# Latent attention: causal selection and block sums on GpSimd, maxima transposed one step later

### Which function is being tuned?

```python
latent_bll = jnp.einsum('bld,dc->blc', x_bld, Wkv_down)
k_blhd = jnp.einsum('blc,chk->blhk', latent_bll, Wk_up)
v_blhd = jnp.einsum('blc,chk->blhk', latent_bll, Wv_up)
attn = jnp.einsum('bqhd,bkhd->bhqk', q_blhd, k_blhd) / jnp.sqrt(jnp.asarray(HD, dtype=x_bld.dtype))
mask = (jnp.arange(l)[None, :] <= jnp.arange(l)[:, None])[None, None]
attn = jax.nn.softmax(jnp.where(mask, attn, neg_inf), axis=-1)
y_blhd = jnp.einsum('bhqk,bkhd->bqhd', attn, v_blhd)
```

### What does the change do?

The causal mask leaves the scores: instead of a mask matmul in each, GpSimd sets the upper triangle of each diagonal block of `prob` to zero after the exponential (`affine_select`). GpSimd also adds the four blocks of `prob` into `acc`, so that the sums are made once a step, in `sums`, from the first 128 columns of block 0 and from `acc`; `prob` gets a second buffer. The maxima of the first two query blocks are made for both heads at once (six jobs for eight), and their transpose is made one step later, as the third job of that step; its row DMA is issued ahead of the loads. The values alone are copied from `pY`, the reciprocals read the sums in PSUM, and the store goes from GpSimd's queue to ScalarE's, two steps later.

```diff
-        prob = r.sb("b_prob", [P, TT, 2, S], F32)
-        y = [r.sb(f"b_y_{k}", [P, 2, S], F32) for k in range(2)]
+        prob = [r.sb(f"b_prob_{k}", [P, TT, 2, S], F32) for k in range(2)]
+        acc = [r.sb(f"b_acc_{k}", [P, 2, S - P], F32) for k in range(2)]
+        y = [r.sb(f"b_y_{k}", [P, S], F32) for k in range(2)]
         rec = [r.sb(f"b_rec_{k}", [P, S], F32) for k in range(2)]
...
+        MAXIMA = [("both", t) for t in range(2)] + [("one", t, h) for t in range(2, TT) for h in range(2)]
+        TURN = ("turn",)
+        TURN_AT = 2
+        OPENING = [(0, job) for job in MAXIMA + [TURN]] + [(1, job) for job in MAXIMA]
+
+        def step_jobs(follow):
+
+            jobs = list(MAXIMA) if follow >= 2 else []
+            if follow >= 1:
+                jobs.insert(min(TURN_AT, len(jobs)), TURN)
+            return jobs
+
...
-            def row(it, k):
-                sp.wait_ge(mT_ready, it + 1)
+            def row(k):
                 sp.dma_start(q2[k][R:R + 1, :, :].bitcast(F32), mT[k][:, :].bitcast(F32)).then_inc(row_in[k], 16)
 
...
             def body(it, k, follow):
+                if follow >= 1:
+                    sp.wait_ge(job_read, turned(it, follow))
+                    row((k + 1) % K)
                 if follow >= 3:
                     at_least(sp, pv_done, it * TT)
                     load(it + 3, (k + 3) % K)
-                if follow >= 2:
-                    row(it + 2, (k + 2) % K)
 
...
+            def cut(it, k, j):
+
+                wait_apart(pool, passed, exp_done, it * TT + j + 1)
+                diagonal = prob[k % 2][:, j, :, P * j:P * (j + 1)]
+                nc.gpsimd.affine_select(out=diagonal, in_=diagonal, compare_op=ALU.is_ge, fill=0.0, base=0,
+                                        pattern=[[0, 2], [1, P]], channel_multiplier=-1).then_inc(cut_done, 1)
+                pool.wait_ge(cut_done, it * TT + j + 1)
+
+            def add(it, k, j):
+                cols = acc[k % 2][:, :, P * (j - 1):S - P]
+                if j == 1:
+                    before = prob[k % 2][:, 0, :, P:S]
+                else:
+                    pool.wait_ge(acc_done, it * ADDS + j - 1)
+                    before = cols
+                nc.gpsimd.tensor_tensor(cols, before, prob[k % 2][:, j, :, P * j:S], ALU.add).then_inc(acc_done, 1)
+
+            def scale(it, k):
+                pool.wait_ge(y_ready, it + 1)
                 pool.wait_ge(rec_done, PIECES * it + PIECES)
                 at_least(pool, stored[k], (it // K) * 16)
-                nc.gpsimd.tensor_tensor(z[k][:, :], y[k % 2][:, 0, :], rec[k % 2][:, :], ALU.mult).then_inc(z_ready, 1)
-                pool.wait_ge(z_ready, it + 1)
-                pool.dma_start(g["z0"][it], z[k][:, :]).then_inc(stored[k], 16)
+                nc.gpsimd.tensor_tensor(z[k][:, :], y[k % 2][:, :], rec[k % 2][:, :], ALU.mult).then_inc(z_ready, 1)
+
+            def body(it, k, follow):
+                for j in range(TT):
+                    cut(it, k, j)
+                    if j >= 1:
+                        add(it, k, j)
+                if not is_first(it):
+                    scale(it - 1, (k - 1) % K)
 
...
+            def copy_values(it, k):
                 act.wait_ge(pv_done, it * TT + TT)
                 at_least(act, z_ready, it - 1)
-                nc.scalar.activation(y[k % 2][:, :, :], pY[:, :, :], ACT.Copy).then_inc(y_ready, 1)
+                nc.scalar.activation(y[k % 2][:, :], pY[:, 0, :], ACT.Copy).then_inc(y_ready, 1)
+
+            def store(it, k):
+                act.wait_ge(z_ready, it + 1)
+                act.dma_start(g["z0"][it], z[k][:, :]).then_inc(stored[k], 16)
 
             def body(it, k, follow):
                 for j in range(TT):
                     act.wait_ge(st_done, it * TT + j + 1)
-                    nc.scalar.activation(prob[:, j, :, P * j:S], pS[:, j % 2, :, P * j:S], ACT.Exp, scale=HD ** -0.5).then_inc(exp_done, 1)
+                    nc.scalar.activation(prob[k % 2][:, j, :, P * j:S], pS[:, j % 2, :, P * j:S], ACT.Exp, scale=HD ** -0.5).then_inc(exp_done, 1)
                     if j == 1 and not is_first(it):
-                        copy_sums(it - 1, k - 1)
+                        copy_values(it - 1, (k - 1) % K)
+                    if j == 2 and not (isinstance(it, int) and it < 2):
+                        store(it - 2, (k - 2) % K)
 
...
+                if job[0] == "both":
+                    t = job[1]
+                    w = P * (t + 1)
+                    for h in range(2):
+                        nc.tensor.matmul(pM[:, slot, h * w:(h + 1) * w], q1[k][:, h, t * P:(t + 1) * P], k1[k][:, 0:w],
+                                         start=h == 0, stop=False, skip_group_check=True)
+                    diagonal = pM[:, slot, 0:2 * w].rearrange("p (h n) -> p h n", h=2)[:, :, P * t:w]
+                    nc.tensor.matmul(diagonal, g["identb"][:, :], g["mask_n"][:, :].unsqueeze(1).broadcast_to([P, 2, P]),
+                                     start=False, stop=True, skip_group_check=True).then_inc(job_done, 1)
...
-                    nc.tensor.matmul(out, k2[k][:, P * j:P * (j + 1)], q2[k][:, h, P * j:S], start=False, stop=False)
-                    last = nc.tensor.matmul(pS[:, j % 2, h, P * j:P * (j + 1)], g["identb"][:, :], g["mask_t"][:, :],
-                                            start=False, stop=True)
+                    last = nc.tensor.matmul(out, k2[k][:, P * j:P * (j + 1)], q2[k][:, h, P * j:S], start=False, stop=True)
                     if h == 1:
                         last.then_inc(st_done, 1)
-                    then(1)
+                    then()
 
             def values(it, k, j):
-                pe.wait_ge(exp_done, it * TT + j + 1)
+                pe.wait_ge(cut_done, it * TT + j + 1)
                 if j == 0:
                     at_least(pe, y_ready, it)
-                for n, w in enumerate((v[k][:, j, :], g["ones"][:, 0:LD])):
+                for h in range(2):
+                    last = nc.tensor.matmul(pY[h * LD:(h + 1) * LD, 0, P * j:S], v[k][:, j, :], prob[k % 2][:, j, h, P * j:S],
+                                            start=j == 0, stop=j == TT - 1)
+                last.then_inc(pv_done, 1)
+
+            def sums(it, k):
+                pe.wait_ge(acc_done, it * ADDS + ADDS)
+                at_least(pe, rec_done, PIECES * it)
+                for lo, hi, src in ((0, P, prob[k % 2][:, 0, :, 0:P]), (P, S, acc[k % 2][:, :, :])):
                     for h in range(2):
-                        last = nc.tensor.matmul(pY[h * LD:(h + 1) * LD, n, P * j:S], w, prob[:, j, h, P * j:S],
-                                                start=j == 0, stop=j == TT - 1)
-                last.then_inc(pv_done, 1)
+                        last = nc.tensor.matmul(pY[h * LD:(h + 1) * LD, 1, lo:hi], g["ones"][:, 0:LD], src[:, h, :],
+                                                start=True, stop=True)
+                last.then_inc(sums_done, 1)
 
...
+                        job = jobs[made]
+                        ahead = 1 if job == TURN else 2
+                        if job == TURN and made == 0:
+                            pe.wait_ge(job_read, first_job(it))
+                        max_job(it + ahead, (k + ahead) % K, job, first_job(it) + made, (first_job(k) + made) % 2)
+                    made += 1
 
                 for j in range(TT):
-                    scores(it, k, j, some)
+                    scores(it, k, j, one)
                     if j >= 2:
                         values(it, k, j - 2)
                     elif not is_first(it):
-                        values(it - 1, k - 1, j + 2)
-                    if j == 1:
-                        some(1)
+                        values(it - 1, (k - 1) % K, j + 2)
+                        if j == 1:
+                            sums(it - 1, (k - 1) % K)
 
```

More of the change, by code:

```diff
@@ L514, in latent_attention, with first_job, turned @@
         loaded, row_in, stored = ([r.sem(f"b_{n}_{k}") for k in range(K)] for n in ("loaded", "row_in", "stored"))
-        ones_set, max_mm, max_red, mT_ready = (r.sem(n) for n in ("b_ones_set", "b_max_mm", "b_max_red", "b_mT_ready"))
-        st_done, exp_done, pv_done, y_ready, rec_done, z_ready = (r.sem(n) for n in (
-            "b_st_done", "b_exp_done", "b_pv_done", "b_y_ready", "b_rec_done", "b_z_ready"))
+        ones_set, job_done, job_read, passed = (r.sem(n) for n in ("b_ones_set", "b_job_done", "b_job_read", "b_passed"))
+        st_done, exp_done, cut_done, acc_done, pv_done, sums_done, y_ready, rec_done, z_ready = (r.sem(n) for n in (
+            "b_st_done", "b_exp_done", "b_cut_done", "b_acc_done", "b_pv_done", "b_sums_done", "b_y_ready", "b_rec_done", "b_z_ready"))
         block = ctx.enter_context(nc.Block())
         STEPS = B * PAIRS
-        MJ = 2 * TT + 1
         LOADS = 6
         PIECES = 4
+        ADDS = TT - 1
```

(111 more changed lines are left out.)

### What does the profiler show before the change?

One profiled execution on the slowest core, in us unless ns is written; L12 is line 12 of the kernel. 1 busy time (PEld: TensorE's weight loads), 2 busy tenths in 40 slices (PEclk: granted clock), 3 DMA queues, 4 the chain that ended last, 5 costly groups with the idle time before them and its releaser, 6 DMA issues. The chain is left out here.

```text
span 3998.0 us, 59569 instructions
## 1 busy us (share of the span) xinstructions
PE 3372.6 (84%) x18722; PEld 2079.3 (52%) x18722; DVE 2353.9 (59%) x5091; ACT 1503.1 (38%) x1853; POOL 278.1 (7%) x284
## 2 busy tenths in 40 slices
PE   7799999989798869888888988988898989885288
PEld 6655555545466635445454544545454545444277
DVE  6655555555345556666666666666666666636543
ACT  2323333323122204444454544445454545451032
POOL 0011111111000010000000000000000000002422
PEclk9999999999899968988898989888988888886599
DMA  7844444444498893444444444343535352413143
GB/s 237 294 120 125 124 125 122 122 125 112 165 305 297 278 189 56 68 67 64 70 64 69 62 71 74 59 79 54 83 51 82 51 88 46 79 37 92 38 101 79
DMA packets 296117, 442.22 MB, mean 111 GB/s; under 512 B 48237, under 2 KB 171467, under 8 KB 291824
## 3 DMA queue, kind: packets, MB, share of 16 engines
q1 hardware_dynamic: 282288, 412.97, 46.1%
q0 software_dynamic: 13760, 28.36, 2.5%
HBM read 280.39 MB, written 164.86 MB: 111 GB/s over the span
## 5 line engine op out<-in xcount | busy, mean ns | idle before, releaser
L1179 ACT ACTIVATE d_prob<-d_pS 128x1024 f32<-128x1024 f32 (+4 forms) x1088 | 992.7, 947 | 1138.1 <-PE d_pS L1273 838.2
L1121 DVE TENSOR_REDUCE d_part<-d_pM 128x1 f32<-128x400 f32 (+1 forms) x2048 | 1049.6, 568 | 585.3 <-PE d_pM L1211 577.6
L1211 PE MATMUL d_pM<-d_kc,d_qc 96*128 96x400 f32 (+1 forms) x2048 | 827.8, 410 | 208.7 <-DMA d_kc<-c1l 208.7
L1273 PE MATMUL d_pS<-d_qc,d_kc 97*128 97x512 f32 (+1 forms) x1664 | 718.8, 438 | 53.8 <-DMA d_qc<-d_mT 53.4
L1211 PEld LDWEIGHTS d_pM<-d_kc,d_qc 96*128 96x128 f32 x2048 | 432.2, 211 | 590.1 <-DVE d_part L1121 313.3
L1239 PE MATMUL d_pY<-d_prob,d_v 128*32 128x512 f32 (+4 forms) x4352 | 577.1, 606 | 0.6 <-ACT d_prob L1179 0.4
L582 DVE TENSOR_REDUCE b_negm<-b_pM 128x1 f32<-128x128 f32 (+3 forms) x512 | 247.5, 484 | 341.5 <-PE b_pM L644 340.9
L1273 PEld LDWEIGHTS d_pS<-d_qc,d_kc 97*128 97x128 f32 (+1 forms) x1664 | 341.0, 206 | 146.8 <-issue 69.0
L618 ACT ACTIVATE b_prob<-b_pS 128x1024 f32<-128x1024 f32 (+3 forms) x256 | 180.2, 704 | 581.6 <-PE b_pS L664 581.6
L1118 DVE TENSOR_REDUCE d_negm<-d_pM 128x1 f32<-128x128 f32 (+3 forms) x512 | 239.0, 488 | 111.4 <-PE d_pM L1204 96.6
L642 PE MATMUL b_pM<-b_k,b_q 128*128 128x128 f32 (+3 forms) x512 | 207.8, 407 | 51.5 <-DMA b_v<-lat_v 50.7
(11 more groups left out here) (244 smaller groups left out, 4139.6 us busy)
## 6 DMA issues: line engine op xcount, KB each, us to landing
b_q<-q0h SPq DMA_DIRECT2D x128, 256.0 KB, 4.4
d_v<-v SPq DMA_DIRECT2D x32, 1024.0 KB
d_kc<-c1h SPq DMA_DIRECT2D x64, 400.5 KB, 13.3
d_kc<-c1l SPq DMA_DIRECT2D x64, 400.5 KB, 16.1
v<-c_vx SPq DMA_DIRECT2D x32, 768.0 KB
q0h<-a_qh SPq DMA_DIRECT2D x16, 1024.0 KB, 4.6
q0l<-a_ql SPq DMA_DIRECT2D x16, 1024.0 KB, 7.5
b_q<-q0l SPq DMA_DIRECT2D x64, 256.0 KB, 4.0
```

The source lines that it names most:

```text
L1121: nc.vector.tensor_reduce(part[k][:, n // NK, n % NK:n % NK + 1], pM[:, slot, 0:KCOLS[n % NK][1]], AX.X, ALU.max, negate=True).then_inc(jo ...
L1179: nc.scalar.activation(prob[0:n, (k * CH + c) % 2, 2 * a:2 * a + 2, lo:S], pS[0:n, a, :, lo:S], ACT.Exp, scale=HW ** -0.5).then_inc(exp_do ...
L1211: nc.tensor.matmul(pM[:, slot, 0:w], qc[k][0:R, h, t * P:(t + 1) * P], kc[k][0:R, h, lo:lo + w], start=True, stop=True).then_inc(job_done, 1)
L1273: last = nc.tensor.matmul(pS[0:n, a, h % 2, lo:S], keys[k][:, h, j * P:j * P + n], qry[k][:, h, lo:S], start=True, stop=bool(cross))
```

### How fast was the old version?

| | before |
|---|---|
| time, median of 3 (us) | 4001.71 (3999.62 to 4005.81) |
| profiled execution, span (us) | 3998.0 |
| PE busy in it | 3372.6 us, 84% |
| DVE busy | 2353.9 us, 59% |
| ACT busy | 1503.1 us, 38% |
| POOL (GpSimd) busy | 278.1 us, 7% |
| mean DMA rate | 111 GB/s |
| mean granted TensorE clock, share of full | 0.892 |
| from 218 to 1018 us (the stage): PE, DVE, ACT, POOL busy (us) | 734.43, 455.87, 242.59, 115.49 |
| granted clock there | 1.00 |

### Faster or slower?

New time over old: 1.0171, so slower.

The changed kernel takes 4076.3 us (median of 4) against 4003.8 us on the same chip: a ratio of 1.0171, 95% interval 1.0149 to 1.0193. It is slower by 1.7%; the forecast was 3970 us.

The account below looks back on a forecast made before the run. Bound: a loop of TensorE work and loading, 12.86 us, 64 steps. Ones matmuls take off 1.0 us, the store adds 0.5 us: net 0.5 us a step, 32 us in all, giving 3970 us, range 3895 to 4015.

Parts of the forecast that it names:

- The bound: In the attention stage, loads close a loop of 4.6 us of TensorE plus 8.25 us of loading, 12.86 us a step.
- The terms of the sum: Per step of the attention stage: 1.0 us off the loop for two ones matmuls, 0.5 us charged for the moved store.
- The forecast net of 0.5 us a step: Gain claimed for each of the attention stage's 64 steps after the store's charge, 32 us in all.
- The step that failed: In the attention stage, TensorE's saving beyond the loop's gain turns into a longer wait for loads; no size given.
- The store's term: The store moves into the loads' stretch; its 0.26 MB priced at 0.9 us of all DMA engines, half charged, 0.5 us.
- The rival named for the slower side: Selects and hand-offs delay the last two blocks' values by 1 us a step beyond the gain: 4035 us; slower 0.18.

### Why the forecast of 3970 us was wrong

**The main cause.** The kernel became slower because TensorE, with less work, waited longer for the loads of each step, and its granted clock fell from 1.00 to 0.87 in the stage. The part of the step that decides when the next loads start then ran partly at 1.2 GHz: from the first maxima matmul to the values that release the buffers it took 4.59 us on average in place of 3.95, though at 2.4 GHz it takes 3.17. With ten useless matmuls a step put into the wait (and, for them, one other wait moved ahead of it), the clock was 0.98, that stretch 3.20 us, and the kernel went from 1.7% slower than before to 0.26% faster (ratio 0.9974, 0.9955 to 0.9993). The kernel before, with 38% of this stage's TensorE instructions left out and nothing moved to GpSimd, gained nothing (ratio 1.0004) at a clock of 0.83. In the changed kernel 9 steps have that stretch at about 5.7 us (granted clock 0.50 in all nine) and take 14.7 us, 8 have it at 3.2 us (1.00 in all eight) and take 12.2 us, and 39 lie between and take 13.8 us.

That the clock lengthens the stretch is shown by these steps. That it falls because TensorE stands still is shown only in part: filling the wait brought the clock back, but the useless matmuls are also more work, and in the kernel before with 38% of the instructions gone a mean wait of 1.5 us came with a lower clock (0.83) than the 3.0 us here (0.87). The Trainium skill, "TensorE: Matmul & The Clock Gate", section "HAM oscillation — how this bites in real kernels", describes a loop in which a wait for a transfer in each pass makes the next pass start at half clock. The trace agrees: a step that began after a wait of 3.25 us had a clock of 0.50 in its first 5.67 us. Not every step did so: one that began after a wait of 2.63 us ran at 1.00.

**The bound was right.** The forecast said that loads close a loop: first job, values of the step before, release, six loads, next first job. With three of the six loads left out the changed kernel's step fell from 13.4 to 10.0 us and the kernel took 3865 us; the clock was back at 0.99 there, so not all of the fall is loading.

**The terms of the sum were nearly right, at a fixed clock.** The forecast took 1.0 us off the loop for the ones matmuls and charged 0.5 us for the store that moves among the loads. At full clock the stretch from first job to the start of the releasing values shortened by 3.95 - 3.17 = 0.78 us, and to the end of the matmuls that release the buffers, as the forecast counted it, by 1.00 us (4.61 to 3.61 in one step of each kernel); the store cost 0.45 us of landing (4.77 us with it among the loads, 4.32 us ahead of them). The forecast net of 0.5 us a step is what the 8 steps with a full-clock stretch show: 12.22 us against 12.73.

**The step that failed** is the sentence that the rest of TensorE's saving turns into a longer wait for loads. It did: 0.6 us became 3.0 us. The forecast priced that wait at nothing: it has no term for the clock, which was 1.00 in the whole stage before. The lower clock costs 4.59 - 3.17 = 1.42 us a step, nearly three times the forecast gain, and with -0.78 us, 0.40 us of landing (4.77 - 4.37) and 0.08 us less from the values to the last issue it makes the 0.97 us by which a step that waits for its loads grew (12.73 to 13.70), to rounding.

**The store's term fed the same loss.** Issued ahead of the loads it took the ratio from 1.0171 to 1.0048, 49 us, where 0.45 us a step explain 29: the wait shrank by half a microsecond, the clock rose to 0.90, and the stretch from first job to values became 0.29 us shorter, which is about the rest.

**The rival named for the slower side was wrong in its mechanism.** It had GpSimd's selects delay the values. GpSimd's work came to 6.7 us a step (about 7 were estimated), and the values waited for probabilities some 2 us in the whole stage.

**A second loss that no step of the forecast had, its cause in part open.** The mixed attention, whose code is the same, took 32 us more in the profiled run. VectorE's program became shorter, by 33 instructions by a count that no trace shows, and in that stage its loop then fetched instructions again: 64 packets of the instruction queue in place of 2, and 67 us of VectorE waiting for its own stream. With 33 useless memsets the packets fell to 4 and those waits vanished. The Trainium skill, "Runtime: NRT & Kernel Launch", section "Instruction fetch mechanics", says that a taken branch to a place outside the two resident blocks of the program forces a fetch. The trace agrees as far as it goes: the packets came with the shift and went when it was undone; the blocks themselves no trace shows. What the fetches cost is open: the ratio fell from 1.0171 to 1.0122 with intervals that overlap, and the stage's profiled length only from 2169.8 to 2164.1 us. In four kernels without refetches it ranged from 2137.7 to 2164.1 us, in four with them from 2166.2 to 2187.1 us. Most of the 32 us is thus not shown to be theirs. The granted clock hardly differed (from 1700 to 3400 us 0.87 before, 0.86 in the changed kernel, 0.87 with the memsets). Why the stage varies that much was not tried.

With the useless matmuls, the early store and the memsets together the kernel took 0.9833 of the time before (0.9791 to 0.9875). So the change can save time, 1.7% of the kernel's, once the clock is held up (by useless work put back on TensorE), the store is out of the way and VectorE's program is padded; as made, the change lost as much. Of these, the memsets alone are not shown to matter.

### What carries over to other kernels?

Where a loop is closed by transfers, work taken off TensorE outside that loop buys only a longer wait, and the granted clock of the work inside it can fall: before trusting a saving, look at what the wait grows to and whether matmuls after such waits run slower. Keep a moved store out of the stretch in which the critical loads run. If an untouched stage changes, look at the instruction queue's packets there.

### What did the runs show of the hardware?

- Mean wait for the loads of a step and granted clock of the stage: 0.6 us and 1.00 before, 0.9 and 0.98 with matmuls in the wait, 1.0 and 0.99 with three of the six loads left out, 2.5 and 0.90 with the early store, 3.0 and 0.87 in the changed kernel. With 38% of the TensorE instructions of before left out it was 0.83 at a wait of only 1.5 us, so the length of the wait alone does not order them.
- A store of 256 KB landed in 2.0 us ahead of the loads and in 4.8 us among them, and delayed the last load by 0.45 us.
- 33 memsets put into one stage's VectorE program took the instruction packets of a later stage from 64 to 4.
